# Last layer of a graph network: the edges' own rows move from the gather loop to the scatter loop

## The edit

The gather loop now turns, activates and scans only the gathered rows; the running sums go straight into `res`. When the node stream is done, a second loop loads each group's own rows, turns them, applies the relu, adds the running sums, multiplies, scales, adds the residual and leaves the result in `res` for the scatter, while GpSimd scatters earlier groups. The diff, with declarations cut:

```diff
--- before.py
+++ after.py
@@ -2299,20 +2299,21 @@
             res = sb("l3_res", [P, groups, EG], F32, ctx)
             xin = bufs("xin", [P, EW, C])
             own = bufs("own", [P, EW, C])
-            hT = bufs("hT", [P, 2, EG], depth=2)
-            agg = bufs("agg", [P, EG], depth=2)
+            hT = bufs("hT", [P, EG], depth=2)
+            ownT = bufs("ownT", [P, EG], depth=2)
             total = bufs("total", [P, EG], depth=2)
+            val = bufs("val", [P, EG], depth=2)
             same = bufs("same", [1, EG], BF16)
             xe = bufs("xe", [P, EG])
...
@@ -2330,15 +2331,15 @@
             assert blocks == groups
             block = ctx.enter_context(nc.Block())
 
-            AT = dict(LOAD=1.166, TURN=0.822, RELU=1.735, AGG=0.354, MM=1.953, OUT=1.324, N_LOADN=0.170, N_LOADX=1.291,
-                      N_TURN=0.362, N_RELU=1.104, N_SUM=1.788, N_OUT=0.357, N_ST=3.637, SAME=1.508)
+            AT = dict(LOAD=1.166, TURN=0.822, RELU=1.735, AGG=0.354, N_LOADN=0.170, N_LOADX=1.291, N_TURN=0.362,
+                      N_RELU=1.104, N_SUM=1.788, N_OUT=0.357, N_ST=3.637, SAME=1.508)
+            LATE = dict(TURN_OWN=0.1, RELU_OWN=0.2, MM=0.3)
 
             @block.sync
             def _(sp):
                 def load(i, h):
                     g = i * U + h
-                    wait(sp, total_ready, g + 1 - U)
-                    sp.dma_start(own[h][:, :, :], group_rows(n3_e, g)).then_inc(loaded[h], 16)
+                    wait(sp, same_spread, g + 1 - U)
                     sp.dma_start(same[h][:, :], same_b[g * EG:(g + 1) * EG].rearrange("(o e) -> o e", o=1)
                                  ).then_inc(loaded[h], 16)
 
@@ -2358,6 +2359,8 @@
 
                 unrolled(sp, U, AT, groups, {"LOAD": load, "N_LOADN": load_n, "N_LOADX": load_x, "N_ST": store})
                 for g in range(groups):
+                    wait(sp, own_turned, g + 1 - U)
+                    sp.dma_start(own[g % U][:, :, :], group_rows(n3_e, g)).then_inc(own_loaded[g % U], 16)
                     wait(sp, res_ready, g + 1 - U)
                     sp.dma_start(xe[g % U][:, :].rearrange("p (w c) -> p w c", w=EW), group_rows(x3_e, g)
                                  ).then_inc(xe_loaded[g % U], 16)
@@ -2389,9 +2392,8 @@
                 def relu_t(i, h):
                     at = i * U + h + 1
                     act.wait_ge(t_ready, at)
-                    wait(act, total_ready, at - 2)
-                    act.activation(hT[h % 2][:, :, :], bk(2 * (h % 2), 2).rearrange("p (k c) -> p k c", k=2), ACT.Relu
-                                   ).then_inc(hT_ready, 1)
+                    wait(act, agg_done, at - 2)
+                    act.activation(hT[h % 2][:, :], bk(2 * (h % 2)), ACT.Relu).then_inc(hT_ready, 1)
 
                 def relu_n(i, h):
                     at = i * U + h + 1
@@ -2399,30 +2401,46 @@
                     wait(act, sum_ready, at - 1)
                     act.activation(flat(nT[0]), node_banks(h), ACT.Relu).then_inc(nT_ready, 1)
 
+                def relu_own(i, h):
+                    at = i * U + h + 1
+                    act.wait_ge(own_turned, at)
+                    wait(act, total_ready, at - 2)
+                    act.activation(ownT[h % 2][:, :], bk(4 + 2 * (h % 2)), ACT.Relu).then_inc(ownT_ready, 1)
+
                 pipeline(act, U, AT, groups, {"RELU": relu_t, "N_RELU": relu_n})
+                pipeline(act, U, LATE, groups, {"RELU_OWN": relu_own})
 
             @block.tensor
             def _(pe):
                 def turn_rows(i, h):
                     at = i * U + h + 1
                     pe.wait_ge(gathered[h], 16 * EW * (i + 1))
-                    pe.wait_ge(loaded[h], 32 * (i + 1))
+                    wait(pe, hT_ready, at - 2)
+                    for w in range(EW):
+                        ins = pe.transpose(edge_tile(h, 0, w), xin[h][:, w, :], ident[:, :])
+                    ins.then_inc(t_ready, 1)
+
+                def spread_same(i, h):
+                    at = i * U + h + 1
+                    pe.wait_ge(loaded[h], 16 * (i + 1))
+                    wait(pe, agg_done, at - 2)
+                    pe.matmul(bk(2 * (h % 2) + 1), ones3[0:1, :], same[h][:, :], start=True, stop=True
+                              ).then_inc(same_spread, 1)
+
+                def turn_own(i, h):
+                    at = i * U + h + 1
+                    pe.wait_ge(own_loaded[h], 16 * (i + 1))
+                    wait(pe, ownT_ready, at - 2)
+                    for w in range(EW):
+                        ins = pe.transpose(btile(4 + 2 * (h % 2), w), own[h][:, w, :], ident[:, :])
+                    ins.then_inc(own_turned, 1)
+
+                def product(i, h):
+                    at = i * U + h + 1
+                    pe.wait_ge(total_ready, at)
                     wait(pe, scaled_ready, at - 2)
                     for w in range(EW):
-                        pe.transpose(edge_tile(h, 0, w), xin[h][:, w, :], ident[:, :])
-                        ins = pe.transpose(edge_tile(h, 1, w), own[h][:, w, :], ident[:, :])
-                    ins.then_inc(t_ready, 1)
-
-                def spread_same(i, h):
-                    at = i * U + h + 1
-                    pe.wait_ge(hT_ready, at)
-                    pe.matmul(bk(2 * (h % 2) + 1), ones3[0:1, :], same[h][:, :], start=True, stop=True
-                              ).then_inc(same_spread, 1)
-
-                def product(i, h):
-                    pe.wait_ge(total_ready, i * U + h + 1)
-                    for w in range(EW):
-                        ins = pe.matmul(edge_tile(h, 0, w), total[h % 2][:, w * C:(w + 1) * C], w3[:, :], start=True,
+                        ins = pe.matmul(btile(5 + 2 * (h % 2), w), total[h % 2][:, w * C:(w + 1) * C], w3[:, :], start=True,
                                         stop=True)
                     ins.then_inc(mm_ready, 1)
 
@@ -2443,7 +2461,9 @@
                                         stop=t % 4 == 3)
                     ins.then_inc(sum_ready, 1)
 
-                pipeline(pe, U, AT, groups, {"TURN": turn_rows, "SAME": spread_same, "MM": product, "N_TURN": turn_n, "N_SUM": sum_n})
+                pipeline(pe, U, AT, groups, {"TURN": turn_rows, "SAME": spread_same, "N_TURN": turn_n, "N_SUM": sum_n})
+                pe.wait_ge(out_ready, groups)
+                pipeline(pe, U, LATE, groups, {"TURN_OWN": turn_own, "MM": product})
 
             @block.vector
             def _(v):
@@ -2452,23 +2472,29 @@
                     v.wait_ge(hT_ready, at)
                     v.wait_ge(same_spread, at)
                     wait(v, agg_done, g)
-                    wait(v, total_ready, at - 2)
-                    first = 0.0 if g == 0 else agg[(h - 1) % 2][:, EG - 1:EG]
-                    v.tensor_tensor_scan(agg[h % 2][:, :], bk(2 * (h % 2) + 1), hT[h % 2][:, 0, :], first, ALU.mult, ALU.add
+                    first = 0.0 if g == 0 else res[:, g - 1, EG - 1:EG]
+                    v.tensor_tensor_scan(res[:, g, :], bk(2 * (h % 2) + 1), hT[h % 2][:, :], first, ALU.mult, ALU.add
                                          ).then_inc(agg_done, 1)
-                    v.wait_ge(agg_done, at)
-                    wait(v, mm_ready, at - 2)
-                    v.tensor_tensor(total[h % 2][:, :], agg[h % 2][:, :], hT[h % 2][:, 1, :], ALU.add
+
+                def add_own(g):
+                    v.wait_ge(ownT_ready, g + 1)
+                    v.wait_ge(agg_done, g + 1)
+                    wait(v, mm_ready, g - 1)
+                    v.tensor_tensor(total[g % U % 2][:, :], res[:, g, :], ownT[g % U % 2][:, :], ALU.add
                                     ).then_inc(total_ready, 1)
 
-                def form_out(i, h):
-                    at, g = i * U + h + 1, i * U + h
-                    v.wait_ge(mm_ready, at)
+                def form_out(g):
+                    v.wait_ge(mm_ready, g + 1)
+                    wait(v, res_ready, g - 1)
                     for w in range(EW):
-                        ins = v.scalar_tensor_tensor(out=res[:, g, w * C:(w + 1) * C], in0=edge_tile(h, 0, w),
+                        ins = v.scalar_tensor_tensor(out=val[g % 2][:, w * C:(w + 1) * C], in0=btile(5 + 2 * (g % U % 2), w),
                                                      scalar=dinv[:, g * EW + w:g * EW + w + 1], in1=b3rows[:, :],
                                                      op0=ALU.mult, op1=ALU.add)
                     ins.then_inc(scaled_ready, 1)
+                    v.wait_ge(scaled_ready, g + 1)
+                    v.wait_ge(xe_loaded[g % U], 16 * (g // U + 1))
+                    v.scalar_tensor_tensor(out=res[:, g, :], in0=val[g % 2][:, :], scalar=0.0, in1=xe[g % U][:, :],
+                                           op0=ALU.max, op1=ALU.add).then_inc(res_ready, 1)
 
                 def form_n(i, h):
                     at = i * U + h + 1
@@ -2477,12 +2503,12 @@
```

(37 more changed lines are left out.)

## The computation

```python
row = jnp.concatenate([edge_index[0], loop])
col = jnp.concatenate([edge_index[1], loop])
deg = jax.ops.segment_sum(jnp.ones_like(col, dtype=x.dtype), col, num_segments=n)
dinv = jnp.where(deg > 0, jax.lax.rsqrt(deg), 0.0)
norm = dinv[row] * dinv[col]
xw = x @ W
msgs = xw[row] * norm[:, None]
out = jax.ops.segment_sum(msgs, col, num_segments=n)
return jax.nn.relu(out + b)
...
h = jnp.maximum(_layernorm(x, axis=-1), 0.0)
x = x + _L3_gnn_ref(h, edge_index, L3_gnn_W, L3_gnn_b)
```

## Where the time went without the edit

| | us |
|---|---|
| median of 3 runs (lowest to highest) | 3723.59 (3713.83 to 3725.82) |
| the profiled execution's own time | 3718.22 |
| its span in the profile | 3716.5 |
| TensorE, VectorE, ScalarE, GpSimd busy in the span | 2846.8, 3041.6, 2574.6, 2421.8 |
| 3300 to 3350 (gathers): TensorE, VectorE, GpSimd busy of 50 | 50.00, 40.45, 38.58 |
| the same stretch: data moved | 389 GB/s |
| 3550 to 3600 (scatters): TensorE, VectorE, GpSimd busy of 50 | 0.00, 0.00, 36.62 |
| the same stretch: data moved | 44 GB/s |

### Profiler output for the unedited kernel

The page is one execution under the profiler, slowest core; times in us unless marked ns, Lnnn a source line. Parts: engine busy times, 40 slices in busy tenths (PEclk is TensorE's granted clock), DMA queues, the critical chain, the costliest instruction groups (busy, mean ns, idle before and its releaser), DMA issues. The chain is left out here.

```text
span 3716.5 us, 59989 instructions
## 1 busy us (share of the span) xinstructions
PE 2846.8 (77%) x15724; PEld 1894.0 (51%) x15724; DVE 3041.6 (82%) x6657; ACT 2574.6 (69%) x5830; POOL 2421.8 (65%) x2371
## 2 busy tenths in 40 slices
PE   3778784589999588898888699999938999899000
PEld 2444442356566366666666454454415776788000
DVE  5999997799999699999999699999967998588400
ACT  3899995487888578788788589999955777333000
POOL 4777772477777567777667477777603444776676
PEclk9999997699999699989999799999967999899555
DMA  4777775498777456666566478888847776899511
GB/s 129 261 265 261 265 258 181 139 252 225 259 246 253 146 186 205 204 196 211 190 209 195 167 244 284 291 285 283 286 139 230 269 262 222 331 392 383 187 44 41
DMA packets 377833, 843.38 MB, mean 227 GB/s; under 512 B 96080, under 2 KB 100850, under 8 KB 377674
## 3 DMA queue, kind: packets, MB, share of 16 engines
q1 hardware_dynamic: 317106, 751.07, 59.0%
q0 software_dynamic: 56448, 88.63, 8.7%
q10 hardware_dynamic: 4152, 2.28, 0.3%
HBM read 462.93 MB, written 381.99 MB: 227 GB/s over the span
## 5 line engine op out<-in xcount | busy, mean ns | idle before, releaser
L642 POOL DMA_INDIRECT l_xin<-t_n,maps_i x392 | 446.8, 1140 | 141.2 <-issue 119.2
L642 POOL DMA_INDIRECT l_xin<-in_x_dram,ends_i x392 | 419.8, 1071 | 161.9 <-issue 155.8
L642 POOL DMA_INDIRECT l_xin<-t_x,maps_i x196 | 236.3, 1206 | 138.3 <-ACT l_nrm L609 92.2
L1612 POOL DMA_INDIRECT row_map<-edge_row,scat_i x196 | 200.4, 1022 | 162.3 <-POOLq L81 95.9
L598 POOL TENSOR_TENSOR l2b_small<-l2b_small,half 128x4 f32<-128x4 f32 x98 | 98.5, 1005 | 305.7 <-DVE l2b_small L586 305.7
L2382 POOL DMA_INDIRECT out_dram<-l_res,scat_i x196 | 196.1, 1000 | 83.7 <-issue 60.9
L1617 POOL DMA_INDIRECT maps_i<-row_map,ends_i x196 | 199.7, 1019 | 69.6 <-issue 64.9
L2373 POOL DMA_INDIRECT l_xin<-t_n,maps_i x196 | 202.2, 1032 | 65.2 <-issue 64.0
L598 POOL TENSOR_TENSOR l1n_small<-l1n_small,half 128x8 f32<-128x8 f32 x98 | 169.9, 1734 | 36.6 <-DVE l1n_small L586 35.1
L845 ACT ACTIVATE l0m_n<-l0m_u,l0m_small 128x128 f32<-128x128 f32 x392 | 156.0, 481 | 41.1 <-DMA t_n<-l0m_n 22.4
L845 ACT ACTIVATE l0n_n<-l0n_u,l0n_small 128x128 f32<-128x128 f32 x392 | 156.1, 480 | 33.7 <-DVE l0n_small L705 33.7
(11 more groups left out here) (398 smaller groups left out, 9533.7 us busy)
## 6 DMA issues: line engine op xcount, KB each, us to landing
l0n_x<-in_x_dram SPq DMA_DIRECT2D x49, 512.0 KB, 5.6
hd_e<-l_hT SPq DMA_DIRECT2D x98, 256.0 KB, 5.1
t_x<-l0n_x SPq DMA_DIRECT2D x49, 512.0 KB, 3.9
t_n<-l0n_n SPq DMA_DIRECT2D x49, 512.0 KB
l0m_x<-in_x_dram SPq DMA_DIRECT2D x49, 512.0 KB, 4.9
t_x<-l0m_x SPq DMA_DIRECT2D x49, 512.0 KB, 6.3
t_n<-l0m_n SPq DMA_DIRECT2D x49, 512.0 KB
l1n_n<-t_n SPq DMA_DIRECT2D x49, 512.0 KB
```

The source lines that it names most:

```text
L642: g.indirect_dma_start(out=dst[:, w, :], out_offset=None, in_=table, in_offset=bass.IndirectOffsetOnAxis(ap=ends[:, c:c + 1], axis=0), bou ...
L1612: g.indirect_dma_start(out=row_map, out_offset=bass.IndirectOffsetOnAxis(ap=scat_i[:, t:t + 1], axis=0), in_=edge_row[:, t:t + 1], in_offs ...
```

## Timing with the edit

Run time stayed within half a per cent, up by 0.44%.

The changed kernel takes 3739.69 us (median of 20 runs, 3726.38 to 3755.73); the kernel before, beside it, 3723.9 us. The ratio is 1.0044, with a 95% interval of 1.0034 to 1.0055: slower by 16 us.

The account below looks back on a forecast made before the run. The prediction took GpSimd to become the bound in the gathers and the scatters to pace the rest. Gap 0, gathers minus 7 and scatters plus 9 gave about +2, so 3726 us, range 3710 to 3744.

Parts of the forecast that it names:

- likeliest case: Whole kernel: time within 0.3% of before, chance 0.57, with 3726 us predicted.
- the sum behind it: Last layer: gap 0, gathers minus 7, scatters plus 9, together about +2 us.
- The gathers: Gather loop: GpSimd becomes the bound, 253.5 us instead of 260.7 from first to last gather, a gain of about 7.
- The gap between gathers and scatters: Last gather to first scatter: stays near 22 us, as 6 us saved and about 6 us added offset each other.
- The chain's half: Before the first scatter: the new chain, with the next group's sum ahead of the scaling, adds about 6 us.
- The loop's half: Behind the last gather: the loop ends an estimated 6 us sooner, since TensorE no longer lags.
- The pace of the new chain: During the scatters: 3.5 to 4.8 us a group, less than four scatters, so they need not wait for it.
- The price of the operations beside the scatters: During the scatters: 98 more VectorE operations at 0.1 to 0.18 us cost 10 to 18, net plus 6 to 14.
- The strongest way to slower: During the scatters: each such VectorE operation delays a scatter by 0.35 us, 34 in all; kernel 3747 us; slower 0.28.
- the rival explanation: During the scatters: loads of own and residual rows slow them; without these transfers, stretch 254, time 3718 us; no chance given.

## Looking back

### Why the prediction was right in its range, and wrong in its likeliest case

The prediction put the likeliest case at no change (3726 us) with a range up to 3744 us; measured were 3739.69 us, 0.44% slower than before. The range held by its width: the sum behind it came to 2 us more, and 16 were measured. The main cause of the loss is that the change places VectorE operations that read both inputs from SBUF, the on-chip memory, beside the scatters (GpSimd's indirect DMAs to the output), and once per group of four scatters such an operation holds up the scatter that is being issued until it ends. While the new chain runs (own rows turned, relu, sum, product, scaling, residual, for each of 49 groups), every second scatter takes 1.42 us instead of 0.98, and the 196 scatters take 275.64 us from the first to the last instead of 257.21: 18.4 us more. The gathers take 6.9 us less and the gap between gathers and scatters 5.3 more, so that the two profiles differ by 16.8 net. With both operations (the sum and the residual) reading one input from PSUM, TensorE's accumulator memory, and the same order of work, the same stretch fell to 253.76 us and the kernel to 0.9981 of the time before (interval 0.9965 to 0.9998).

- **The gathers.** Predicted: with 12 TensorE instructions a group gone, GpSimd's own pace of 1.30 us a gather is the bound, 253.5 us from first to last. Measured 253.74, and 253.79 to 254.21 in the four other runs. Right: the long gather of 1.17 us per group went away with VectorE's sum, and the mean fell from 1032 to 997 ns, which over 196 gathers is the whole gain. TensorE, busy 50.00 of 50 us from 3300 to 3350 before, is busy 40.71 there after, and in the profile of the change GpSimd does not wait for it at all. No run takes out only the TensorE instructions or only the sum.
- **The gap between gathers and scatters.** Predicted: near 22 us, since the loop ends 6 us sooner behind the last gather and the new chain costs 6 more. Measured 27.81 in the profile of the change and 23.99 to 28.82 in the four other runs with the same order of work, against 22.55 before: 1.4 to 6.3 us longer. The chain's half was mis-sized: from the node stream's last VectorE result to the first scatter it took 5.4 us before, and 13.2 to 13.3 in all five runs after, so 7.8 to 7.9 more, not 6. The loop's half differs from run to run: that last result came 17.15 us after the start of the last gather before (3443.85 against 3426.70), 14.52 in the profile of the change (3439.39 against 3424.87), and 10.8 to 15.6 in the other four, so 1.5 to 6.4 us sooner, where 6 were forecast. Of the 13.3 us, 3.9 pass before the first turn, because the own rows' load is issued only behind the last store and then has to land. Another part is TensorE's clock. From 3440 to 3455 the granted clock was 0.66 on average, after TensorE had stood still for 5.15 us; the first turn of own rows took 1.09 us and the first product 2.08, at the lower of the two levels (1.2 GHz), where they take 0.60 and 1.16 later, with 1.00 granted. The turns of the next groups, at 3447.64 and 3451.98, were slow as well. The lines: the last result of the node stream before, and, from the changed kernel's timeline, the same, the own rows' load, the first turn and the first product:

```profile
3442.62 1.23 DVE L2477 SCALAR_TENSOR_TENSOR l_x<-ps,l_x 128x1024 f32<-128x1024 f32 x1
```

```profile
3438.16 1.23 DVE L2503 SCALAR_TENSOR_TENSOR l_x<-ps,l_x 128x1024 f32<-128x1024 f32 x1 [0.87 <-PE ps L2460]
3439.79 0.43 SPq L2363 DMA_DIRECT2D l_own<-t_n  x1
3443.27 1.09 PE L2435 MATMUL ps<-ident,l_own 128*128 128x128 f32 x4 [5.15 <-DMA l_own<-t_n]
3445.77 2.08 PE L2443 MATMUL ps<-w,l_total 128*128 128x128 f32 x8 [1.41 <-DVE l_total L2483]
...
3455.45 0.60 PE L2435 MATMUL ps<-ident,l_own 128*128 128x128 f32 x4
```

- **The pace of the new chain.** Predicted 3.5 to 4.8 us a group, less than four scatters. Measured 3.01 from residual to residual in most groups, 3.08 in about every fourth. The conclusion held: after the first group no scatter waited for data.
- **The price of the operations beside the scatters.** This step failed. The prediction took the 0.1 to 0.18 us by which one gather was held in the old loop as the price of each of 98 operations, and forecast some 9 us net. Measured were 21.9 us of holding, 18.4 more than the scatters took before. What was read there was one overlap, not a price: that gather began 0.30 us before the sum ended and was held 0.17. A scatter that began 0.57 us before the residual ended was held 0.44. Both fit one reading: an issue (GpSimd's work for one indirect DMA) that begins while the operation runs stands still from about 0.13 us after its start until the operation ends. In the five traces with such operations 303 scatters begin 0.05 us or more into one, and each took what this reading gives, to within 0.04 us. How much is lost depends on how early in the operation the issue begins.
- **Why it is lost in every group.** Each of the two operations comes round every 3.01 us; that is the chain's own pace, for with both inputs moved and no scatter held it was 2.99. Two scatters take 2 x 1.287 = 2.57 us. A held scatter is let go when the operation ends, so the second one after it begins again inside the next operation, and is held in turn: 2.57 + 0.44 = 3.01. The scatters fall into step with the chain. (An estimate from these numbers, tried by no run: the longest hold is 0.69 - 0.13 = 0.56 us, so with operations more than 2.57 + 0.56 = 3.13 us apart the scatters would slip out of step.) So one operation per group is enough to cause nearly the whole loss. With the residual read from PSUM and only the sum on two SBUF inputs, the scatters took 275.03 us; the other way round 273.71. Only with both moved did they fall to 253.76. The excess over that, 21.9 us, is within a few tenths of 49 x 0.44 = 21.6 us.
- **Why the kernel before paid so little for the same residuals.** There the 49 residuals ran in a burst, with pauses set by their loads, beside the first fifth of the scatters. Of the scatters 14 were held, 3.6 us in all, and the whole stretch was 257.21 us, 3.5 more than without any holding. The change spread the operations over 49 groups, in step with the scatters.
- **The strongest way to slower** was named as 0.35 us for each of 98 operations, 34 us in all. The mechanism was the one that came about; its size is 0.44 us for one of the two in each group, 21.9 us in all.

The transfers of own and residual rows, which also run beside the scatters now, were the rival explanation. With them left out after the first four groups, data moved at 38 instead of 212 GB/s, and the scatters still took 275.98 us. So they are not the cause.

The Trainium skill, on its page "SBUF — State Buffer", section "Who interferes with whom", states that a VectorE instruction with two SBUF inputs contends with a GpSimd instruction that reads SBUF, because the second input comes through an interface that both share. The traces agree: 1.42 us against 0.98 for a scatter, by the place of one input alone. The same section says that in a probe `tensor_tensor` did not stall a DMA, and infers as the reason that the making of descriptors needs only the write interface, which `tensor_tensor` leaves free; here, with the sum (a `tensor_tensor`) as the only one of the two on SBUF inputs alone, indirect DMA issues took 1.42 us, and the measurement decides. Which read of the issue stands still, no run shows.

### What to carry to other kernels

Before work is moved beside a stream that GpSimd issues, look at each VectorE operation in it and count its SBUF inputs; leaving one input in PSUM, when a bank is free, removed the whole hold here without a change in the arithmetic or in VectorE's time. Do not price a hold from one overlap: compare the period of the operation with that of the issues, since an issue that is released by the operation's end can meet the next one in step. And removing one of two holders may give back nothing (0.6 of 21.9 us), so take both away before the theory is dropped.

### What the runs showed of the hardware

- An indirect DMA that scatters 128 rows of 512 bytes costs GpSimd 0.98 us and a pause of 0.30 where nothing holds it, at 220 GB/s moved (with one input of each operation in PSUM) as at 38 (without the transfers).
- It is held by an operation with two SBUF inputs that is already running at its start, and not by one that begins later in it: in the changed kernel a scatter at 3549.32 that met the last 0.57 us of a residual took 1.42 us, and one at 3551.05 that met only the last 0.08 us of a sum 0.98. In the kernel before, a scatter at 3493.18 took 0.98 although a residual began at 3493.44, inside it, and that residual took its usual 0.69.
- Which of the two gives way changes in the first hundredths of a microsecond. In the kernel before, four scatters began 0.03 to 0.04 us after a residual had; they took 0.98 to 1.00, unheld, and the residual took 0.75 to 0.76 instead of 0.69. A scatter that began 0.06 us after a sum had, where only the sum kept two SBUF inputs, was held (1.49). From the kernel before, then from that run:

```profile
3493.18 0.98 POOL L2382 DMA_INDIRECT out_dram<-l_res,scat_i  x1 [0.30 <-issue]
3493.44 0.69 DVE L2484 SCALAR_TENSOR_TENSOR l_res<-l_res,l_xe 128x512 f32<-128x512 f32 x1
...
3499.09 0.75 DVE L2484 SCALAR_TENSOR_TENSOR l_res<-l_res,l_xe 128x512 f32<-128x512 f32 x1 [1.14 <-DMA l_xe<-x_e]
3499.12 0.98 POOL L2382 DMA_INDIRECT out_dram<-l_res,scat_i  x1 [0.30 <-issue]
```

```profile
3557.47 0.69 DVE L2482 TENSOR_TENSOR l_total<-l_res,l_ownT 128x512 f32<-128x512 f32 x1 [0.62 <-ACT l_ownT L2407]
3557.53 1.49 POOL L2384 DMA_INDIRECT out_dram<-l_res,scat_i  x1 [0.30 <-issue]
```

- VectorE's own time for the operations did not depend on the place of the input: 693 against 687 ns for the sum, 692 against 691 for the residual.
